# The value projections of two attention layers, made channel-major from rounded products and turned by transposes

## What was changed

V is now made channel-major like Q and K: its weights are split into `wh` and `wl` as well (4 instead of 3 tiles' pairs per split in attention 1, 3 instead of 2 in attention 2), and six fp32r products of 258 columns go into bank 7. ScalarE adds the bias and copies them to a new tile `vf`; TensorE turns `vf` with two transposes of 128 columns back into bank 7 (`turn_values`, placed between `scores(n+1)` and `output(n)`); VectorE copies the result to `vt`. The last token's values are a column of `vf`, so the one-column products, their bias addition and the packed row of biases go. VectorE's `tokens` moves from the end of the pair's work to just behind `mask` or `hide`. In attention 1, the gate is projected ahead of V.

```diff
@@ -30,8 +30,8 @@
 HP = 8
-A0_W = 4 * C * P + D + 4 + P
-A1_W = 3 * C * P + D + 3 + P
+A0_W = 4 * C * P + D + 4
+A1_W = 3 * C * P + D + 3
 A2_W = QUADS * 2 * C * P
@@ -342,8 +342,8 @@
         ar = Arena(floor)
-        wh = [ar.take(f"wh{s}", 3 * C * P, dtype=fr) for s in range(2)]
-        wl = [ar.take(f"wl{s}", 3 * C * P, dtype=fr) for s in range(2)]
+        wh = [ar.take(f"wh{s}", 4 * C * P, dtype=fr) for s in range(2)]
+        wl = [ar.take(f"wl{s}", 4 * C * P, dtype=fr) for s in range(2)]
         attn = ar.at
@@ -356,7 +356,8 @@
         rs0 = ar.take("rs0", 2, T)
-        lastp, lastv, vl0 = ar.take("lastp", 2), ar.take("lastv", 1), ar.take("vl0", 2)
+        lastp, lastv = ar.take("lastp", 2), ar.take("lastv", 1)
+        vf0 = [ar.take(f"vf0{i}", N) for i in range(2)]
         E0 = -EMIN
@@ -374,23 +375,12 @@
                     pe.wait_ge(sem("a0_prep"), n)
-                    pe.wait_ge(sem("pair_vsb"), n)
                 w = (wh[s], wl[s])
...
                                     [x[:, k, :] for x in xs], k == 0, k == C - 1)
-                    return mm
-
-                def token_major():
-                    pe.wait_ge(sem("a0_xn"), 2)
-                    w = raw("a0", n)[:, 3 * C * P:4 * C * P]
-                    for t in range(2):
-                        for k in range(C):
-                            pe.matmul(ps[:, 7, t * P:(t + 1) * P], XN2[:, k, t * P:(t + 1) * P], w[:, k * P:(k + 1) * P], start=(k == 0), stop=(k == C - 1))
-                    for k in range(C):
-                        mm = pe.matmul(ps[:, 7, 2 * P:2 * P + 1], w[:, k * P:(k + 1) * P], XN2[:, k, N - 1:N], start=(k == 0), stop=(k == C - 1))
                     return mm
@@ -399,8 +389,16 @@
                     feature_major(1, 1).then_inc(sem("a0_proj"), 1)
-                token_major().then_inc(sem("pair_vt"), 1)
                 feature_major(2, 2).then_inc(sem("a0_proj"), 1)
+                if n:
+                    pe.wait_ge(sem("pair_vsb"), n)
+                feature_major(7, 3).then_inc(sem("pair_vt"), 1)
+
+            def turn_values(n):
+                pe.wait_ge(sem("pair_vf"), n + 1)
+                for t in range(2):
+                    mm = pe.transpose(ps[:, 7, t * P:(t + 1) * P], vf0[n % 2][:, t * P:(t + 1) * P], ident)
+                mm.then_inc(sem("pair_vturn"), 1)
 
@@ -455,11 +453,13 @@
             scores(0)
+            turn_values(0)
             project(1)
...
                     scores(n + 1)
+                    turn_values(n + 1)
                 output(n)
@@ -498,8 +498,8 @@
                 if n >= 2:
-                    act.wait_ge(sem("a0_proj"), 2 * n - 2)
-                act.copy(wh[n % 2], raw("a0", n)[:, 0:3 * C * P]).then_inc(sem("pair_wh"), 1)
+                    act.wait_ge(sem("pair_vt"), n - 1)
+                act.copy(wh[n % 2], raw("a0", n)[:, 0:4 * C * P]).then_inc(sem("pair_wh"), 1)
 
@@ -523,6 +523,8 @@
                 act.activation(g0[n % 2], ps[:, 2, 0:N], ACT.Silu, bias=w[:, 1283:1284]).then_inc(sem("a0_vg"), 1)
+                act.wait_ge(sem("pair_vt"), n + 1)
+                act.activation(vf0[n % 2], ps[:, 7, 0:N], ACT.Identity, bias=w[:, 1282:1283]).then_inc(sem("pair_vf"), 1)
                 if n + 2 < HP:
@@ -532,7 +534,7 @@
                 dve.wait_ge(sem("pair_wh"), n + 1)
-                dve.tensor_tensor(wl[n % 2], raw("a0", n)[:, 0:3 * C * P], wh[n % 2].bitcast(f32), ALU.subtract).then_inc(sem("pair_wl"), 1)
+                dve.tensor_tensor(wl[n % 2], raw("a0", n)[:, 0:4 * C * P], wh[n % 2].bitcast(f32), ALU.subtract).then_inc(sem("pair_wl"), 1)
 
@@ -579,11 +581,8 @@
             def tokens(n):
-                w = raw("a0", n)
-                dve.wait_ge(sem("pair_vt"), n + 1)
-                dve.tensor_scalar(vl0[:, n % 2:n % 2 + 1], ps[:, 7, 2 * P:2 * P + 1], w[:, 1282:1283], None, ALU.add)
-                dve.tensor_tensor(vt0[n % 2], ps[:, 7, 0:2 * P].rearrange("p (a b) -> p a b", b=P), over(w[:, 1284:1284 + P], 2), ALU.add)\
-                    .then_inc(sem("pair_vsb"), 1)
+                dve.wait_ge(sem("pair_vturn"), n + 1)
+                dve.tensor_copy(vt0[n % 2], ps[:, 7, 0:2 * P].rearrange("p (a b) -> p a b", b=P)).then_inc(sem("pair_vsb"), 1)
 
@@ -593,7 +592,7 @@
                 dve.wait_ge(sem("a0_last"), n + 1)
-                dve.tensor_tensor(lastv, vl0[:, n % 2:n % 2 + 1], ps[:, 3, 0:1], ALU.mult).then_inc(sem("a0_lastv"), 1)
+                dve.tensor_tensor(lastv, vf0[n % 2][:, N - 1:N], ps[:, 3, 0:1], ALU.mult).then_inc(sem("a0_lastv"), 1)
                 dve.wait_ge(sem("pair_o"), n + 1)
@@ -607,24 +606,23 @@
             prep(0)
-            tokens(0)
             residual()
...
             mask(0)
+            tokens(0)
             prep(1)
-            tokens(1)
             for n in range(HP):
...
                     mask(n + 1)
+                    tokens(n + 1)
                 if n >= 4:
...
                     prep(n + 2)
-                    tokens(n + 2)
 
@@ -1265,7 +1263,7 @@
         vt1 = [ar.take(f"vt1{i}", 2, P) for i in range(2)]
-        vl1 = ar.take("vl1", 2)
+        vf1 = [ar.take(f"vf1{i}", N) for i in range(2)]
         vs1 = ar.take("vs1", 2, P)
@@ -1280,19 +1278,22 @@
                 if n:
-                    pe.wait_ge(sem("pair_vsb"), HP + n)
                     pe.wait_ge(sem("pair_qk"), HP + n)
...
                 mm.then_inc(sem("a1_proj"), 1)
-                v = raw("a1", n)[:, 2 * C * P:3 * C * P]
+                if n:
+                    pe.wait_ge(sem("pair_vsb"), HP + n)
+                for k in range(C):
+                    mm = split3(pe, ps[:, 7, 0:T], [x[:, (2 * C + k) * P:(2 * C + k + 1) * P] for x in w], [x[:, k, :] for x in xs], k == 0, k == C - 1)
+                mm.then_inc(sem("pair_vt"), 1)
+
+            def turn_values(n):
+                pe.wait_ge(sem("pair_vf"), HP + n + 1)
                 for t in range(2):
-                    for k in range(C):
-                        pe.matmul(ps[:, 7, t * P:(t + 1) * P], XN2[:, k, t * P:(t + 1) * P], v[:, k * P:(k + 1) * P], start=(k == 0), stop=(k == C - 1))
-                for k in range(C):
-                    mm = pe.matmul(ps[:, 7, 2 * P:2 * P + 1], v[:, k * P:(k + 1) * P], XN2[:, k, N - 1:N], start=(k == 0), stop=(k == C - 1))
-                mm.then_inc(sem("pair_vt"), 1)
+                    mm = pe.transpose(ps[:, 7, t * P:(t + 1) * P], vf1[n % 2][:, t * P:(t + 1) * P], ident)
+                mm.then_inc(sem("pair_vturn"), 1)
 
@@ -1343,13 +1346,15 @@
                     act.wait_ge(sem("pair_vt"), HP + n - 1)
-                act.copy(wh[n % 2][:, 0:2 * C * P], raw("a1", n)[:, 0:2 * C * P]).then_inc(sem("pair_wh"), 1)
+                act.copy(wh[n % 2][:, 0:3 * C * P], raw("a1", n)[:, 0:3 * C * P]).then_inc(sem("pair_wh"), 1)
 
...
                 act.activation(k1[n % 2], ps[:, 1, 0:N], ACT.Identity, bias=w[:, 1025:1026]).then_inc(sem("pair_qk"), 1)
+                act.wait_ge(sem("pair_vt"), HP + n + 1)
+                act.activation(vf1[n % 2], ps[:, 7, 0:N], ACT.Identity, bias=w[:, 1026:1027]).then_inc(sem("pair_vf"), 1)
 
@@ -1377,7 +1382,7 @@
                 dve.wait_ge(sem("pair_wh"), HP + n + 1)
-                w = slice(0, 2 * C * P)
+                w = slice(0, 3 * C * P)
                 dve.tensor_tensor(wl[n % 2][:, w], raw("a1", n)[:, w], wh[n % 2][:, w].bitcast(f32), ALU.subtract).then_inc(sem("pair_wl"), 1)
@@ -1395,11 +1400,8 @@
             def tokens(n):
-                w = raw("a1", n)
-                dve.wait_ge(sem("pair_vt"), HP + n + 1)
-                dve.tensor_scalar(vl1[:, n % 2:n % 2 + 1], ps[:, 7, 2 * P:2 * P + 1], w[:, 1026:1027], None, ALU.add)
-                dve.tensor_tensor(vt1[n % 2], ps[:, 7, 0:2 * P].rearrange("p (a b) -> p a b", b=P), over(w[:, 1027:1027 + P], 2), ALU.add)\
-                    .then_inc(sem("pair_vsb"), 1)
+                dve.wait_ge(sem("pair_vturn"), HP + n + 1)
+                dve.tensor_copy(vt1[n % 2], ps[:, 7, 0:2 * P].rearrange("p (a b) -> p a b", b=P)).then_inc(sem("pair_vsb"), 1)
 
@@ -1421,7 +1423,7 @@
 
-                dve.tensor_tensor(og1[:, N - 1:N], ps[:, 6, N - 1:N], vl1[:, n % 2:n % 2 + 1], ALU.add).then_inc(sem("pair_og"), 1)
+                dve.tensor_tensor(og1[:, N - 1:N], ps[:, 6, N - 1:N], vf1[n % 2][:, N - 1:N], ALU.add).then_inc(sem("pair_og"), 1)
 
@@ -1429,23 +1431,21 @@
 
+            hide(0)
             tokens(0)
-            hide(0)
             values(0)
-            tokens(1)
             for n in range(HP):
...
                     hide(n + 1)
+                    tokens(n + 1)
                 for k in A1_SPARE[n]:
...
                     values(n + 1)
-                if n + 2 < HP:
-                    tokens(n + 2)
 
@@ -2232,15 +2232,14 @@
         pairs.append(pack(*[by_part(i["L0_attn_W" + n][rows].T) for n in ("Q", "K", "g", "V")],
-                          i["L0_attn_WO"][:, rows].T, *[col(i["L0_attn_b" + n][rows]) for n in ("Q", "K", "V", "g")],
```

(4 more changed lines are left out.)

## The program it belongs to

```python
# attention 1: linear attention with a decay per channel
xn = _layer_norm(x, ln_gamma, ln_beta)
Q = (xn @ WQ.T + bQ).reshape(batch, seq_len, N_HEADS, D_HEAD)
K = (xn @ WK.T + bK).reshape(batch, seq_len, N_HEADS, D_HEAD)
V = (xn @ WV.T + bV).reshape(batch, seq_len, N_HEADS, D_HEAD)
gate = jax.nn.silu(xn @ Wg.T + bg).reshape(batch, seq_len, N_HEADS, D_HEAD)
...
def step(h, qkv):
    q, k, v = qkv
    h = alpha[None, :, :, None] * h + k[:, :, :, None] * v[:, :, None, :]
    o = jnp.einsum('bhi,bhij->bhj', q, h)
    return (h, o)
...
o = o * gate
y = o.reshape(batch, seq_len, D_INNER) @ WO.T + bO
return residual + y

# attention 2: causal, softmax over the queries (axis -2)
normed = x * jax.lax.rsqrt(jnp.mean(x * x, axis=-1, keepdims=True) + EPS)
qkv = normed @ W_qkv.T + b_qkv
...
scores = jnp.einsum('bqhd,bkhd->bhqk', q, k)
scores = jnp.where(causal_mask, -jnp.inf, scores)
attn = jax.nn.softmax(scores, axis=-2)
z = jnp.einsum('bhqk,bkhd->bqhd', attn, v)
return z @ W_o.T + b_o
```

## The kernel as it stood

| | us |
|---|---|
| time, median of 3 runs | 626.63 (626.41 to 626.7) |
| span of the profiled execution, slowest core | 624.8 |
| spans of the eight cores | 620.3 to 624.8 |
| PE busy over the span | 589.4 (94%) |
| DVE busy | 407.8 (65%) |
| ACT busy | 309.8 (50%) |
| POOL busy | 97.6 (16%) |
| chain that ended last: PE | 81% of the span |
| one pair of attention 1, from one `output` to the next (53.01 to 60.52) | 7.51 |
| one pair of attention 2, from one `output` to the next (236.07 to 241.89) | 5.82 |

### Its profile

One profiled execution on the slowest core, in us unless ns is written; L12 is line 12 of the kernel. 1 busy time (PEld: TensorE's weight loads), 2 busy tenths in 40 slices (PEclk: granted clock), 3 DMA queues, 4 the chain that ended last, 5 costly groups with the idle time before them and its releaser, 6 DMA issues.

```text
span 624.8 us, 15785 instructions; the slowest of 8 cores (620.3 to 624.8 us)
## 1 busy us (share of the span) xinstructions
PE 589.4 (94%) x5323; PEld 547.4 (88%) x5323; DVE 407.8 (65%) x1010; ACT 309.8 (50%) x745; POOL 97.6 (16%) x119
## 2 busy tenths in 40 slices
PE   7799898999999999889999999999999889989997
PEld 6799887999999988789998864799998879979996
DVE  1677566988786467669988364489977477950101
ACT  2822225663654155547766235377664647804331
POOL 0122210026345000000000100000100065630100
PEclk9999799999999999999999999999999999999999
DMA  8823333295423035533853031028943100210960
GB/s 230 278 69 137 137 136 136 75 340 210 175 78 116 2 102 173 199 136 141 331 222 135 15 123 69 1 73 272 344 191 120 67 1 2 69 68 26 330 220 10
DMA packets 14283, 86.83 MB, mean 139 GB/s; under 512 B 1596, under 2 KB 2302, under 8 KB 6014
## 3 DMA queue, kind: packets, MB, share of 16 engines
q1 hardware_dynamic: 14206, 85.83, 39.8%
HBM read 85.62 MB, written 0.20 MB: 137 GB/s over the span
## 4 chain that ended last, share of the span: by engine, by line
PE 81%; DVE 7%; issue 6%; ACT 5%; POOL 1%; DVEq 0%; ACTq 0%; POOLq 0%
PE ps L275 37%; PE ps L752 5%; PE ps L1148 5%; PE ps L1839 4%; PE ps L189 4%; PE ps L413 3%; PE ps L1853 2%; PE ps L452 1%; PE ps L1504 1%; PE ps L1326 1%; PE ps L1302 1%; PE ps L391 1%; PE ps L1292 1%; PE ps L1559 1%; PE ps L282 1%
## 5 line engine op out<-in xcount | busy, mean ns | idle before, releaser
L189 PE MATMUL ps<-mean_sb 128*128 128x128 f32 x382 | 53.4, 283 | 4.0 <-DVE HT L1429 1.6
L189 PEld LDWEIGHTS ps<-mean_sb 128*128 128x128 f32 x382 | 48.3, 197 | 7.3 <-issue 7.1
L1255 POOL TENSOR_TENSOR HT<-HT,f0scaled 128x516 f32<-128x516 f32 x8 | 35.1, 4387 | 82.8 <-DVE f0scaled L1205 82.8
L2007 DVE TENSOR_TENSOR_SCAN hb<-dA,h,ps 128x256 f32<-128x256 f32 x64 | 42.4, 725 | 7.6 <-ACT dA L1929 4.7
L1171 ACT ACTIVATE f0raw<-ps 128x516 f32<-128x516 f32 x36 | 21.9, 609 | 37.7 <-PE ps L275 36.3
L1176 ACT ACTIVATE f3hid<-ps,vecs 128x130 f32<-128x130 f32 x64 | 20.1, 366 | 32.9 <-PE ps L752 32.9
L1839 PE MATMUL ps<-dg,dt 128*128 128x256 f32 x128 | 33.3, 384 | 2.4 <-DVE hb L2007 0.8
L1203 DVE SCALAR_TENSOR_TENSOR f3scaled<-ps,vecs,f3rows 128x130 f32<-128x130 f32 x16 | 4.9, 348 | 43.9 <-PE ps L1148 36.7
L225 ACT ACTIVATE SQ<-XC 128x258 f32<-128x258 f32 (+1 forms) x17 | 7.1, 420 | 49.1 <-DVE XC L248 48.9
L752 PE MATMUL ps<-XN,ring 128*128 128x130 f32 x256 | 30.0, 275 | 0.3 <-DVE XN L240 0.3
L1148 PE MATMUL ps<-f3hid,ring 128*128 128x130 f32 x256 | 30.0, 274 | 0.0
(11 more groups left out here) (767 smaller groups left out, 2070.4 us busy)
## 6 DMA issues: line engine op xcount, KB each, us to landing
ring<-in_w_f_up SPq DMA_DIRECT2D x33, 1024.0 KB, 6.1
ring<-in_w_f_dn SPq DMA_DIRECT2D x25, 1024.0 KB, 8.0
ring<-in_w_a SPq DMA_DIRECT2D x8, 706.0 KB, 17.3
ring<-in_w_a SPq DMA_DIRECT2D x8, 577.5 KB, 4.3
f2rowsb<-f_rows SPq DMA_DIRECT2D x1, 2193.0 KB, 19.9
f2rowsa<-f_rows SPq DMA_DIRECT2D x1, 1548.0 KB, 12.1
f1rowsb<-f_rows SPq DMA_DIRECT2D x1, 1032.0 KB, 10.5
ring<-in_w_a SPq DMA_DIRECT2D x1, 1024.0 KB, 14.8
```

The lines of the kernel that those rows point to most:

```text
L189: pe.matmul(ps[:, bank, 0:P], x, x, start=True, stop=True)
L1255: pool.tensor_tensor(self.h[:, :, 0:w], self.h[:, :, 0:w], self.scaled[u % 2], ALU.add).then_inc(self.sem("added"), 1)
L2007: ins = dve.tensor_tensor_scan(hb3[q % HB][:, i, :], dA3[q % DA][:, i, :], state_in(q)[:, i, :], h03[:, ct, n:n + 1], ALU.mult, ALU.add)
```

## Timing with the edit

Change in run time: +1.2%.

The changed kernel takes 634.38 us (median of 4 runs, 632.26 to 635.91) against 626.52 us before (626.21 to 626.7): ratio 1.0123, 95% interval 1.0108 to 1.0138. Forecast were 630.8 us and a range of 625.6 to 634.0. The direction was right, the amount too small.

A forecast was written before the change was run, and what follows sets the result against it. TensorE was taken to bound both attentions, with two other chains nearly as long. Terms +0.8 + 0.7 + 2.5 + 1.0 - 0.4 = +4.6 us, taken as +4.2, gave 630.8 us, 8 in 10 between 625.6 and 634.0.

The forecast's parts named there:

- TensorE's own sum: Both attentions: products save 0.41 us, transposes add 0.22 per pair; 3 us less over 16 pairs on TensorE alone, not expected.
- Attention 1, the chain from Q and K: Attention 1: GpSimd's scaled keys don't get shorter with V; +0.12 us for each of 7 pairs, +0.8 us.
- its start and end: Attention 1: wider splits at the start and the later `tokens` at the end give +0.7 us.
- Attention 2, the bias copy ahead of the cast: Attention 2: ScalarE's copy waits for V, delays cast and subtraction; output about 0.5 us late in 5 pairs, +2.5 us.
- `tokens` ahead of the spare expert work: Attention 2: VectorE's `tokens`, placed ahead of the spare expert work, costs perhaps 1 us more.
- the 0.4 us that the first pair was to give back: Attention 2: the first pair gives 0.4 us back.
- for slack not seen: Whole kernel: the summed +4.6 us was taken as +4.2 us, for slack the prediction had not seen.

## Review

### Why the prediction was right in its direction and too small

The forecast was +4.2 us, 630.8 us, with 8 chances in 10 between 625.6 and 634.0; measured were 634.38 us against 626.52, +7.9 us (ratio 1.0123, 1.0108 to 1.0138), 0.4 us above that range. The step that failed is the sum itself. It added up waits of one undisturbed core and took them for the time of the slowest of eight, with nothing for stops of TensorE and for stretches at half clock; and it left out what the experts ahead of attention 2 lose.

**Main cause.** The cheaper V products bought nothing, since TensorE's work was not what ended last where they stood, and what was put around them stands in the chains that do. On a core that kept its full clock (1.000 in both profiles) the kernel went from 621.2 to 626.8 us: attention 1 +3.25, of which 1.8 is a stop of TensorE, the experts ahead of attention 2 +0.80, attention 2 +2.00 us, and -0.5 us elsewhere. Changing attention 1 alone cost 3.5 us (ratio 1.0056, 1.0037 to 1.0074), attention 2 alone 1.3 us (1.0020, 1.0010 to 1.0031), each against the kernel before, run beside it. The slowest core lost more by stretches at half clock.

**TensorE's own sum: right, and rightly set aside.** The prediction reckoned 0.41 us saved by the products and 0.22 added by the transposes per pair, about 3 us for the kernel, and said that this gain would not be seen. The six products took 0.72 to 0.83 us in place of 1.23. The two transposes and the output product behind them took 1.24 us in place of 1.06, so +0.18 for the transposes. TensorE's busy time on the clean core fell from 587.1 to 583.2 us, and the core's time rose by 5.6.

**Attention 1, the chain from Q and K: right, and a little too low.** The prediction saw 0.25 us of slack between GpSimd's last scaled key and the scores, and forecast +0.12 us per pair, +0.8 in all, and +0.7 for its start and end. The start took 0.42 and the end 0.51 us more. The five middle steps from output to output took 38.54 us. Before, they took 37.98 us on the same core, but one of them was 0.3 us longer there than on other cores; on another core at full clock they took 37.70, so a middle pair lost 0.17 us. With the transposes moved ahead of the scores, into TensorE's wait, these five steps fell to 37.66 us with the same instructions: work behind the scores lengthened the chain, work in the wait did not. VectorE's scaled copies end this chain in some pairs and GpSimd's in others.

**Attention 2, the bias copy ahead of the cast: the mechanism right, the terms too high.** The step was: ScalarE's copy waits for V and holds up the cast, the cast holds up VectorE's subtraction, `og1` comes behind it, output about 0.5 us late in 5 pairs, +2.5. The trace shows TensorE idle for 0.18 to 0.46 us ahead of each of these five outputs, and five steps grew from 29.08 to 30.94 us, +1.9. With the copy moved behind the cast attention 2 fell from 60.15 to 58.42 us, of the 58.15 before. Also too high was the 1 us for `tokens` ahead of the spare expert work, and the 0.4 us that the first pair was to give back did not come (from the norm to the first output +0.2): together +0.6 was forecast and +0.1 is left. Between the norms +3.1 us was forecast and +2.0 measured.

**Missing term: the experts ahead of attention 2.** The prediction counted the wider splits at the start of attention 1 only. In attention 2 the first two subtractions stand directly ahead of the centring and took 1.82 us instead of 1.29; with attention 2 alone changed the stretch grew by 0.43 us. The trace of before shows the place: the same two subtractions, end to start with the centring. With attention 1 alone changed the same stretch grew by 0.38 us, behind a longer idle time of VectorE (0.46 us instead of 0.10) in the routing, whose cause is open. Both together: +0.80 us.

**Missing term: a stop of TensorE inside the scores.** In the pair with the stop attention 1 took 9.27 us from output to output on the clean core instead of 7.50. The stops fell after 1979, 2235 or 2491 instructions issued to TensorE and nowhere else, a multiple of 256 apart, also when 24 instructions were added ahead; and at each of them a packet of TensorE's instruction queue had ended 1.2 to 1.6 us before the engine went on. The Trainium skill, page "Runtime: NRT & Kernel Launch", section "Instruction fetch mechanics", says that an engine's instruction memory is refilled in blocks of 16 KiB, 256 instructions, by a DMA queue of the sequencer's own, at a cost it calls "mostly hidden". The trace agrees with the block (45 instruction packets of 16 KB), and at these borders not with the hiding: the stops took 0.9 to 1.9 us, while no other border shows one. In the profile of before three of eight cores had one, the slowest among them; in all five profiles with the changed attention 1 and no added filler every core had one. So for the clean core it is 1.8 of the 3.25 us; for the slowest it replaces one that was already there. The late packets had started late: 4.0 to 5.7 us behind the border before, where the earlier ones on the clean core took 0.9 to 3.9, while weights were being loaded; that the loads put them off was not tested.

**Missing term: half clock.** The slowest core of the changed kernel had a granted clock of 0.989 against 0.993, with two stretches at the lower of the two levels (0.50, 1.2 GHz), from 30.8 and 88.8 us on, where the slowest before had one, from 69.5. The early one cost that core 2.3 us up to its first output product, against the clean core. The late one follows the stop, and six of the eight cores had one there. The early one begins after TensorE's wait ahead of the first scores, and this wait grew from at most 1.35 us to 1.8 to 2.0 us: V got shorter, its operands' chain did not, so the time saved became idle time. Of 39 cores with a wait of 1.78 us or more, in five profiles with the changed attention 1, 18 fell to half clock there; of 16 with the old attention 1 (at most 1.36 us) 2 did; of 8 with the wait filled by six more filler products none. This makes the cause likely, and the times alone (1.0088, 1.0072 to 1.0104 with the filler, against 1.0104, 1.0048 to 1.0161 beside it) don't prove it.

**Range.** It ended at 634.0, 0.4 us below the time. The terms of the sum were for a core at full clock, and there +5.6 us was measured against +4.6 summed up. That these two are near each other is in part luck: the stop (+1.8) and the experts (+0.8) were missing, and attention 2 came out 1.1 us cheaper than forecast. The 0.4 us taken off "for slack not seen" found no slack. The prediction had no term for what a longer wait does to the slowest of eight cores, though the cores of before already lay between 620.3 and 624.8 us. Where the whole +7.9 us goes is not settled in full: the slowest core's span grew by 7.4 us in the profile, the two halves cost 4.8 us together, and the whole change run again cost 6.5.

### What to carry to other kernels

Making a stage of a full engine cheaper pays only if nothing else ends with it: look for the second chain, here 0.25 us behind, and put new work into the wait that the saving opens, not behind it. In queues with a fixed order ask of each new instruction what it waits for and who stands behind it: a 0.48 us copy that waited for V cost 1.73 us over five pairs, and moving it by one place gave that back. Where the metric is the slowest core, cost the change on an undisturbed core and on the slowest apart, and count a new wait of TensorE twice, once as a wait and once for the clock that may fall behind it.

### What the runs showed of the hardware

- TensorE's instruction stream arrives in pieces of 256 instructions, and a piece can be late: stops of 0.9 to 1.9 us that no semaphore explains, each after 1979, 2235 or 2491 instructions. In the changed kernel a packet ended on core 4 at 85.18 us, and TensorE went on at 86.72; over all 72 stops it was 1.2 to 1.6 us from the packet's end to the next instruction.
- A 128x128 float32 transpose is one instruction. Two took 0.37 us in the chain, where the eight instructions of four float32 products of the same size took 0.89.
- After waits of about 1.8 to 2.0 us the clock fell on 18 of 39 cores, after waits of at most 1.36 us on 2 of 16. With one and the same program it fell on some cores and not on others.
- Of the cores with a stop of TensorE in attention 1, six of eight in the changed kernel and all three in the one before had a stretch at half clock (0.50) that began during the stop or at most 1.4 us behind it.
